# Running maximum from PSUM, four probability slots, and another share of the sums between VectorE and GpSimd

### What does this kernel compute?

```python
def _gat_layer(x, W, adj):
    proj = x @ W
    Wh, Ws = jnp.split(proj, 2, axis=-1)
    scores = Wh @ Ws.T
    a = jax.nn.softmax(scores, axis=-1) * adj
    out = a @ Wh
    out = out + x
    return jax.nn.leaky_relu(out, NEG_SLOPE)

x = _layernorm(x + L0(x, adj))        # L0: the layer above, twice
x = _layernorm(x + L1(x, adj))        # L1, L2, L3: graph layers
x = _layernorm(x + L2(x, adj))
x = _layernorm(x + L3(x, adj))
```

### What does the change do?

- `chunk_max` reads the unit's scores from PSUM instead of from the copy in SBUF; only the first unit of a group is read from the copy. `keep_scores` waits for that maximum before it copies.
- The probabilities and their low parts have 4 slots instead of 2. `shift` runs three units ahead instead of two and waits for `attend` of the unit four before; `hi` keeps two slots.
- VectorE's list in a step becomes: `lo`, `add_up`, `chunk_max`, `shift`, then row work. GpSimd's list stays: `add_up` of its units, then the mask.
- GpSimd sums units 2 and 5 of each 8 in layer 1 and 1, 3, 5 in layer 2 (before: 1, 3, 5 and 1, 2, 3, 5, 6); VectorE sums the others.
- Scores run 11 units ahead instead of 10; the order at the ends of the groups and between the layers is changed to suit.

```diff
-    LEADS = 10
+    LEADS = 11
+    SLOTS = 4
...
-        return p in ((1, 3, 5) if l == 0 else (1, 2, 3, 5, 6))
+        return p in ((2, 5) if l == 0 else (1, 3, 5))
...
         def keep_scores(u):
             act.wait_ge(s_wide, nth(WIDE, f"S{u}"))
+            ge(act, s_max, maxima(u))
             ge(act, s_sub, u - PAIRS + 1)
...
-            dve.wait_ge(s_taken, nth(WIDE, f"S{u}"))
+            dve.wait_ge(s_wide, nth(WIDE, f"S{u}"))
             if p == 1:
+                dve.wait_ge(s_taken, nth(WIDE, f"S{u - 1}"))
                 ge(dve, s_bc, G)
                 first = sT[0]
             else:
                 dve.wait_ge(s_max, maxima(u - 1))
                 first = rmax
-            nc.vector.tensor_tensor(rmax[:, :, :], first[:, :, :], sT[p][:, :, :], ALU.max).then_inc(s_max, 1)
+            nc.vector.tensor_tensor(rmax[:, :, :], wide[WIDE.index(f"S{u}") % 2].rearrange("p (a n) -> p a n", a=2),
+                                    first[:, :, :], ALU.max).then_inc(s_max, 1)
...
         def shift(u):
...
-            ge(dve, s_hi, u - 1)
-            ge(dve, s_lo, u - 1)
-            nc.vector.tensor_tensor(prob[u % 2][:, :, :], sT[u % PAIRS][:, :, :],
+            ge(dve, s_att, u - SLOTS + 1)
+            nc.vector.tensor_tensor(prob[u % SLOTS][:, :, :], sT[u % PAIRS][:, :, :],
                                     ob0[:, None, :].broadcast_to([P, 2, CH]), ALU.subtract).then_inc(s_sub, 1)
...
         for s in range(UNITS):            # vector, the core of a step
...
-            if ahead and not turn:
-                shift(s + 2)
...
+            lo(s)
+            if s + 2 < UNITS and not PER - 2 <= s < PER:
                 add_up(s + 2)
...
+            if not lead and s + LEADS < UNITS:
+                chunk_max(s + LEADS)
...
+            if s + 3 < UNITS and not PER - 3 <= s < PER:
+                shift(s + 3)
...
-            if s + 1 < UNITS and s != PER - 1 and not (ahead and turn):
-                lo(s + 1)
```

More of the change, by code:

```diff
@@ L63 @@
 WIDE = ("V0_0", "G0_0", "S0", "S1", "S2", "S3", "S4", "S5", "G0_1", "S6", "S7", "V0_1", "S8", "V0_2", "S9", "G0_2",
-        "S10", "S11", "V0_3", "S12", "S13", "G0_3", *(f"S{u}" for u in range(14, 32)),
-        "G1_0", "S32", "S33", "S34", "S35", "V1_0", "S36", "S37", "G1_1",
-        "V1_1", "G1_2", "S38", "S39", "V1_2", "V1_3", "G1_3", *(f"S{u}" for u in range(40, 64)))
+        "S10", "S11", "S12", "V0_3", "S13", "S14", "G0_3", *(f"S{u}" for u in range(15, 32)),
+        "G1_0", "S32", "S33", "S34", "S35", "V1_0", "S36", "G1_1", "S37",
+        "V1_1", "G1_2", "V1_2", "S38", "S39", "V1_3", "G1_3", *(f"S{u}" for u in range(40, 64)))
 WIDE_SPLIT = tuple(name for name in WIDE if name[0] != "S")
-NARROW = ("s0", "x0", "x1", "x2", "s1", "x3", "x4", "x5", "x6", "s2", "x7", "x8", "x9", "x10", "x11", "s3",
[2 rows of a table removed]
+NARROW = ("s0", "x0", "x1", "x2", "x3", "s1", "x4", "x5", "x6", "x7", "s2", "x8", "x9", "x10", "x11", "s3",
[2 rows of a table added]
           "t11", "p11", "t12", "t13", "p12", "t14", "p13", "t15", "p14", "p15")
@@ L227, in quick_program @@
         wg_raw = [sb(f"gat_weight_raw{l}", [P, KT, 2 * D], F32, staged) for l in range(LAYERS)]
+        wt_l = [sb(f"gat_weight_turned_lo{l}", [P, 2, KT, D], F32R, staged) for l in range(LAYERS)]
         wt_h = [sb(f"gat_weight_turned_hi{l}", [P, 2, KT, D], F32R, staged) for l in range(LAYERS)]
-        wt_l = [sb(f"gat_weight_turned_lo{l}", [P, 2, KT, D], F32R, staged) for l in range(LAYERS)]
-    prob = [sb(f"probabilities{u}", [P, 2, CH], F32, early) for u in range(2)]
+    with ExitStack() as in_place:
+        prob = [sb(f"probabilities{r}", [P, 2, CH], F32, in_place) for r in range(SLOTS)]
+    pl = [sb(f"probabilities_lo{r}", [P, 2, CH], F32R, early) for r in range(SLOTS)]
     ph = [sb(f"probabilities_hi{u}", [P, 2, CH], F32R, early) for u in range(2)]
-    pl = [sb(f"probabilities_lo{u}", [P, 2, CH], F32R, early) for u in range(2)]
     rmax = sb("running_max", [P, 2, CH], F32, early)
@@ L419, in rows_due @@
         if l == 0:
-            if g in (0, 1) and i % 2 == 0:
-                return g * TPC + i // 2
+            if g in (0, 1) and i in (0, 2, 3, 4):
+                return g * TPC + (0, 2, 3, 4).index(i)
             if g == 2 and i < TPC:
@@ L640, in mask_unit @@
             tiles = slice(2 * (u % 2), 2 * (u % 2) + 2)
-            nc.gpsimd.tensor_tensor(prob[u % 2][:, :, :], prob[u % 2][:, :, :], mask[n % 3][:, tiles, :],
+            nc.gpsimd.tensor_tensor(prob[u % SLOTS][:, :, :], prob[u % SLOTS][:, :, :], mask[n % 3][:, tiles, :],
                                     ALU.mult).then_inc(s_msk, 1)
@@ L736, in exp @@
             act.wait_ge(s_sub, u + 1)
-            nc.scalar.activation(prob[u % 2][:, :, :], prob[u % 2][:, :, :], ACT.Exp).then_inc(s_exp, 1)
+            nc.scalar.activation(prob[u % SLOTS][:, :, :], prob[u % SLOTS][:, :, :], ACT.Exp).then_inc(s_exp, 1)
         def hi(u):
@@ L741, in hi @@
             ge(act, s_att, u - 1)
-            if u == 0:
-                act.wait_ge(s_m, 2)
-            copy(ph[u % 2][:, :, :], prob[u % 2][:, :, :]).then_inc(s_hi, 1)
+            if u < 2:
+                act.wait_ge(s_m, u + 1)
+            copy(ph[u % 2][:, :, :], prob[u % SLOTS][:, :, :]).then_inc(s_hi, 1)
         def cast(t):
@@ L817, in scalar @@
         cast(4)
+        exp(0)
         values(0, 1)
-        exp(0)
         keep_scores(8)
+        exp(1)
         values(0, 2)
         cast(5)
-        exp(1)
         keep_scores(9)
         hi(0)
+        exp(2)
         queries(0, 2)
+        keep_scores(10)
         cast(6)
@@ L831, in scalar @@
             l = s // PER
[L832 to L856, removed]
+            lead = PER - LEADS <= s < PER
+            turned, before_it = rows_projected_in(s), rows_projected_in(s - 1)
             if s == PER:
@@ L860, in scalar @@
                 values(1, 1)
+                rows_hi(NT - 4)
                 queries(1, 2)
-                for t in range(NT - TPC, NT):
-                    rows_hi(t)
+                rows_hi(NT - 3)
+                rows_hi(NT - 2)
+                values(1, 2)
+                rows_hi(NT - 1)
                 keep_scores(38)
                 keep_scores(39)
-                values(1, 2)
                 values(1, 3)
+                exp(32)
                 queries(1, 3)
-                exp(32)
                 keep_scores(40)
@@ L873, in scalar @@
                 hi(32)
+                exp(34)
+                keep_scores(42)
                 act.wait_ge(s_w1raw, 16)
-                act.wait_ge(s_wide, nth(WIDE, "G1_3"))
                 copy(w1h[:, :, :], w1_raw[:, :, :]).then_inc(s_w1h, 1)
-            turned, before_it = rows_projected_in(s), rows_projected_in(s - 1)
+            if s % PAIRS == 0 and s % PER:
+                keep_out(G - 1)
             if before_it is not None and before_it % TPC:
                 n_moving(before_it)
[L880 to L891, removed]
+            if turned is not None and turned % TPC < 1:
                 n_hi(turned)
@@ L894, in scalar @@
                 rows_hi(rows_turned_in(s))
-            if s % PAIRS != PAIRS - 2 or s + 2 >= UNITS:
-                if s + 1 < UNITS:
-                    hi(s + 1)
+            if s + 1 < UNITS and s != PER - 1:
+                hi(s + 1)
+            if s + 3 < UNITS and not PER - 3 <= s < PER:
+                exp(s + 3)
+            if turned is not None and turned % TPC >= 1:
+                n_hi(turned)
+            if not lead and s + LEADS < UNITS:
+                keep_scores(s + LEADS)
+            elif s == 21:
+                queries(1, 0)
+            elif 22 <= s <= 25:
+                keep_scores(s + 10)
+            elif s == 26:
+                values(1, 0)
+            elif s == 27:
+                keep_scores(36)
+            elif s == 28:
+                queries(1, 1)
+            elif s == 29:
+                keep_scores(37)
             if turned is not None and turned % TPC == 0:
@@ L903, in scalar @@
                 queries(0, 3)
+            if s == 4:
+                next_weights()
             if s % 2 and s < 19:
                 cast((s + 13) // 2)
-            if s == 4:
-                next_weights()
             if s == 19:
@@ L911, in scalar @@
                 exp_table()
-            if s == 20:
-                check(0)
-            if l and s % 2 == 0 and (s - 20) // 2 < NT:
+            if s >= 20 and s % 2 == 0 and (s - 20) // 2 < NT:
                 check((s - 20) // 2)
@@ L1114, in shift @@
             dve.wait_ge(s_bc, u // PAIRS + 1)
-            if u < 2:
+            if u < LAYERS:
                 dve.wait_ge(s_wt, u + 1)
-            ge(dve, s_hi, u - 1)
-            ge(dve, s_lo, u - 1)
-            nc.vector.tensor_tensor(prob[u % 2][:, :, :], sT[u % PAIRS][:, :, :],
+            elif u < 2 * LAYERS:
+                dve.wait_ge(s_m, u - LAYERS + 1)
+            ge(dve, s_att, u - SLOTS + 1)
```

(181 more changed lines are left out.)

6 lines of the change are left out of this document (2 added, 4 removed), and 4 rows, old and new, of the table NARROW.

### What does the profiler show before the change?

One profiled execution on the slowest core, in us unless ns is written; L12 is line 12 of the kernel. 1 busy time (PEld: TensorE's weight loads), 2 busy tenths in 40 slices (PEclk: granted clock), 3 DMA queues, 4 the chain that ended last, 5 costly groups with the idle time before them and its releaser, 6 DMA issues.

```text
span 930.4 us, 11421 instructions
## 1 busy us (share of the span) xinstructions
PE 750.4 (81%) x4130; PEld 645.7 (69%) x4130; DVE 666.6 (72%) x926; ACT 386.2 (42%) x523; POOL 296.7 (32%) x187
## 2 busy tenths in 40 slices
PE   7997868778777788887867778567658999999995
PEld 6876757667667676776756667457646777888984
DVE  3458877886886773677788788779756776787545
ACT  3564535445446552444435554444432324122111
POOL 0015324424423520345344245353706610000400
PEclk9999988988989898988888899788889999999998
DMA  6564633432433240033223241152336822121002
GB/s 214 193 208 131 162 110 91 158 113 92 118 87 117 76 142 6 1 90 112 70 81 101 79 130 35 35 128 68 93 75 130 177 86 86 57 68 35 1 30 66
DMA packets 129984, 89.63 MB, mean 96 GB/s; under 512 B 102912, under 2 KB 123264, under 8 KB 125824
## 3 DMA queue, kind: packets, MB, share of 16 engines
q1 hardware_dynamic: 129920, 88.82, 33.5%
HBM read 46.86 MB, written 16.78 MB: 68 GB/s over the span
## 4 chain that ended last, share of the span: by engine, by line
PE 40%; DVE 32%; issue 16%; ACT 9%; DMA 2%; DVEq 0%; SPq 0%; ACTq 0%; POOL 0%; POOLq 0%
PE scores L1637 29%; DVE probabilities_lo L1053 11%; DVE probabilities L1119 7%; PE outputs L1637 6%; DVE running_max L1097 5%; ACT scores_kept L693 3%; ACT probabilities L737 3%; PE narrow L1637 2%; PE narrow L1647 2%; DMA adjacency_row<-in_adj 1%; DVE keep L1177 1%; DVE keep L1163 1%; DVE zb L1158 1%; ACT adjacency_row L693 1%; DVE running_sum L1132 1%
## 5 line engine op out<-in xcount | busy, mean ns | idle before, releaser
L1637 PE MATMUL outputs<-values,probabilities_hi 128*128 128x256 f32 x1024 | 221.9, 317 | 81.9 <-DVE probabilities_lo L1053 63.0
L641 POOL TENSOR_TENSOR probabilities<-probabilities,mask 128x1024 f32<-128x1024 f32 x64 | 163.9, 2560 | 294.0 <-DVE running_sum L1128 158.2
L1637 PEld LDWEIGHTS outputs<-values,probabilities_hi 128*128 128x128 f32 x1024 | 186.0, 222 | 97.5 <-DVE probabilities_lo L1053 75.8
L737 ACT ACTIVATE probabilities<-probabilities 128x1024 f32<-128x1024 f32 x64 | 67.8, 1059 | 235.1 <-DVE probabilities L1119 235.1
L1637 PE MATMUL outputs<-values,probabilities_lo 128*128 128x256 f32 x512 | 159.2, 311 | 0.0
L1097 DVE TENSOR_TENSOR running_max<-running_max,scores_kept 128x1024 f32<-128x1024 f32 x48 | 109.4, 2279 | 50.8 <-ACT scores_kept L693 50.8
L1637 PE MATMUL scores<-pm,adjr 128*128 128x512 f32 x512 | 133.7, 402 | 2.3 <-DVE zb L1447 1.4
L1053 DVE TENSOR_TENSOR probabilities_lo<-probabilities,probabilities_hi 128x1024 fp32r<-128x1024 f32 x64 | 131.2, 2050 | 4.3 <-ACT probabilities_hi L693 4.3
L630 POOL TENSOR_TENSOR running_sum<-running_sum,probabilities 128x1024 f32<-128x1024 f32 x32 | 76.6, 2395 | 116.5 <-ACT probabilities L737 116.5
L1637 PEld LDWEIGHTS outputs<-values,probabilities_lo 128*128 128x128 f32 x512 | 113.5, 222 | 0.0
L1637 PEld LDWEIGHTS scores<-pm,adjr 128*128 128x128 f32 x512 | 92.6, 189 | 20.6 <-DVE zb L1447 1.9
(11 more groups left out here) (184 smaller groups left out, 1058.9 us busy)
## 6 DMA issues: line engine op xcount, KB each, us to landing
adjacency_row<-in_adj SPq DMA_DIRECT2D x32, 1024.0 KB, 5.5
adjacency_halves<-adjacency_row SPq DMA_DIRECT2D x16, 512.0 KB, 3.2
features_scratch<-xs SPq DMA_DIRECT2D x32, 128.0 KB, 1.9
xres<-features_scratch SPq DMA_DIRECT2D x32, 128.0 KB, 2.1
keep<-in_x SPq DMA_DIRECT2D x4, 512.0 KB, 8.9
xres<-in_x SPq DMA_DIRECT2D x16, 128.0 KB, 2.0
self_term_scratch<-rst SPq DMA_DIRECT2D x16, 128.0 KB, 1.7
rin<-self_term_scratch SPq DMA_DIRECT2D x16, 128.0 KB, 2.2
```

The lines of the kernel that those rows point to most:

```text
L641: nc.gpsimd.tensor_tensor(prob[u % 2][:, :, :], prob[u % 2][:, :, :], mask[n % 3][:, tiles, :], ALU.mult).then_inc(s_msk, 1)
L737: nc.scalar.activation(prob[u % 2][:, :, :], prob[u % 2][:, :, :], ACT.Exp).then_inc(s_exp, 1)
L1637: return nc.tensor.matmul(o, l, r, start=start, stop=stop)
```

### How long did it take before?

| What | Value |
| --- | --- |
| time, median of 3 runs | 932.93 us |
| the profiled execution's own time / its span | 932.28 us / 930.4 us |
| TensorE / VectorE / ScalarE / GpSimd busy, whole span | 81% / 72% / 42% / 32% |
| 100 to 700 us (nearly all of the units): TensorE busy | 448.3 us of 600 |
| 100 to 700 us: VectorE busy | 456.2 us of 600 |
| 100 to 700 us: granted TensorE clock | 0.84 to 0.90 |
| 700 to 930 us (graph layers): TensorE busy, granted clock | 216.7 us of 230, 0.98 |
| 100 to 700 us: TensorE waits for `lo` ahead of `attend` | 57.5 us, 28 times |
| GpSimd: 64 masks / 32 sums | 163.9 / 76.6 us, mean 2560 / 2395 ns |
| chain that ended last: TensorE / VectorE / issue / ScalarE | 40% / 32% / 16% / 9% |

### What was expected?

The prediction took VectorE to set the pace in the attention stage. Its terms, 57 + 48 - 15 - 25 = 65 us of VectorE's time, were counted as 60 us: 933 - 60 = 873 us, range 825 to 912 us.

### What happened to the run time?

New time over old: 0.902, so faster.

The kernel takes 844.25 us (median of 4 runs, 837.17 to 848.27) against 934.07 us for the kernel before, run beside it. The ratio is 0.902, with a 95% interval of 0.895 to 0.909: about 90 us less. The prediction was 873 us, with a range of 825 to 912 us; the time lies inside, and the gain is half as large again as the 60 us forecast.

What follows compares the result with a forecast made beforehand.

Steps and rivals of the forecast that it cites:

- the 60 us forecast: Whole kernel: of 65 us less VectorE time, 60 us counted as gain, some being lost at group ends and between layers.
- 65 us less work for VectorE: VectorE in the attention stage: 57 + 48 - 15 - 25 = 65 us of its time saved.
- VectorE sets the pace, and steps with operands in SBUF stand still while GpSimd works, steps that read PSUM don't.: Attention stage: VectorE busy 456 of 600 us; steps with all operands in SBUF seem to stand still while GpSimd works.
- Maxima: 57 us less.: VectorE, attention stage: 45 maxima become PSUM readers and fall from 2.49 to about 1.22 us, 57 us less.
- Low parts: up to 48 us less, because they come before the sum that releases the mask.: VectorE, attention stage: most of 61 low parts fall from 2.00 to about 1.22 us, up to 48 us less.
- Twelve more sums: 15 us.: VectorE, attention stage: twelve more sums at 1.225 us each cost 15 us.
- 25 us given back to collisions with GpSimd's sums.: VectorE, attention stage: the 20 sums left to GpSimd still hold some low parts or sums, taking 25 us back.
- The deeper ring lets units flow without waiting for one another.: Attention stage: a deeper ring frees units from waiting for one another, so VectorE's 65 us lies on the path nearly whole.
- Nearly all of VectorE's gain lies on the path, and TensorE's clock rises.: Attention stage: 60 of 65 us come off the time; TensorE pauses less and its clock, 0.84 to 0.90, should rise.
- Slower, if the copy's new wait held the score banks.: Copy waiting for the maximum keeps score banks filled, TensorE stands: 948 us; chance 0.05 for slower by over 1%.

### Why the gain came, and why it was larger than predicted

**Main cause.** The running maximum no longer reads the scores' copy in SBUF. With the rest of the change kept and the maximum put back to that copy, the kernel took 920.0 us instead of 844.3: 76 us of the gain. It acts in two ways. First, VectorE need not wait for the copy, which stood behind the exponential in ScalarE's list (2.04 us most times): with the maximum still read from SBUF, but one unit later so that the copy was mostly made, the kernel took 876.9 us, 43 us less. Second, a maximum with a PSUM operand doesn't stand still beside GpSimd, and with it other steps of VectorE do so less: from 876.9 to 844.3 us, the last 33, VectorE's busy time falls by 52.7 us, 25.6 of it in the maxima. Two things blur this division. The run that put the maximum back also had to swap it with the shift, which was not timed by itself, so the 76 and the 43 us hold what that swap costs: VectorE waited 104.7 us for copies there, 58.1 in the kernel before. And 22.9 us of that wait were left in the run one unit later, so the 33 us may hold some of it.

**The PSUM read needs a list that fits it.** Alone in the kernel before, it brought 34 us (901.5 us), since the copy then waited for the maximum, the high parts for the copy, and the low parts 69.4 us for them. With the high parts also moved ahead of the copy in ScalarE's list it was 868.0 us. The last 24 us come with the rest of the change, among it low parts first in VectorE's list, the shift three units ahead and four slots: the mean of the low parts falls from 1979 to 1406 ns. Which of these gives how much was not tried; GpSimd's smaller share of the sums gives nothing that the runs can show.

**Why more than forecast.** The forecast counted 65 us less work for VectorE; it became 97.4 less, above all because collisions with GpSimd took back about 10 us instead of 25 and row steps, which were not counted, became 12.4 us shorter.

Point by point:

- *VectorE sets the pace, and steps with operands in SBUF stand still while GpSimd works, steps that read PSUM don't.* Right, but half of the rule. Beside a mask a maximum took 3.16 us from SBUF and 1.22 with a PSUM operand. What was not seen is that the one that starts second stands still: with the low parts placed behind the sum that releases the mask, they started 0.25 us ahead of the mask in one step and took 1.22 us, and the mask took 2.97 instead of 2.15. The Trainium skill, "SBUF — State Buffer", section "Who interferes with whom", says that a VectorE instruction with two SBUF inputs contends with a GpSimd instruction that reads SBUF, that the later one blocks until the first is done, and that one with at most one SBUF input, outside its 2-port performance modes, does not contend; the traces agree, with 3.16 us against 1.22, and with the mask's 2.97 against 2.15.
- *Maxima: 57 us less.* The size was right: 55.8 us in the stage (111.9 us for 45 to 56.1 for 46), 59.7 over the whole run. But it was only the stretched time. The 53.4 us that VectorE waited for copies in front of those 45 maxima (41.6 and 11.8 us) were put at nothing, and the runs show that this wait bears on the time (920.0 us with it, 876.9 with most of it gone). VectorE's idle time as a whole did not fall with it, 263.8 us before and 274.1 after, as it now waits for TensorE's scores instead.
- *Low parts: up to 48 us less, because they come before the sum that releases the mask.* The size was about right, 41.3 us less over the run, but that place is not needed: with the low parts behind that sum the kernel took 846.1 us, the same, and their mean was 1350 ns instead of 1406. There they started just ahead of the mask, and the mask stood still.
- *Twelve more sums: 15 us.* 14.5 us. As a trade against GpSimd's time it came to nothing: with the old shares the kernel took 842.8 us.
- *25 us given back to collisions with GpSimd's sums.* This is the step that was mis-sized. The low parts fell short of the forecast 48 us by 6.7, and the step that adds the two halves of a group's sum became 3.2 us longer, so about 10 us were given back. Row steps became 12.4 us shorter, which was not counted (the residual's addition fell from 1151 to 556 ns, the normed rows from 801 to 621). VectorE's busy time fell by 97.4 us instead of 65.
- *The deeper ring lets units flow without waiting for one another.* Not borne out as the main reason. In the kernel before the shift waited 13.6 us in the stage, and 10.2 of those for the group maximum's broadcast, so the wait for a free slot was small; and with two slots kept, the maximum read from PSUM and the high parts ahead of the copy, the kernel took 868.0 us, 67 us less than before. The slots also allow the new order, and what they give by themselves stays open, within the last 24 us.
- *Nearly all of VectorE's gain lies on the path, and TensorE's clock rises.* The sizes came out so: 87.1 us of span for 97.4 of VectorE, TensorE's idle time down by 60 us and its busy time by 27, with the granted clock at 0.944 instead of 0.910. As a rule it does not hold, so there is luck in it. With the PSUM read alone VectorE was busy 78 us less and 34 us came off; with the maximum read from the copy one unit later it was busy 18 us longer than with the read in the unit's own step, and the time was 43 us less. What VectorE waits for counts as well as how long it works. Whether the clock rose only because the pauses shrank was not tried apart.
- *Slower, if the copy's new wait held the score banks.* This did not come. In the run with the PSUM read alone the copy's wait hit the high parts behind it, and the low parts waited 69.4 us for them. TensorE's scores waited 0.8 us for copies in that run and 0.5 in the kernel after.

### What carries over to other kernels?

Where VectorE and GpSimd work side by side, count a VectorE step's mean against the same step's shortest time; here what lay above was mostly standing still, and an operand in PSUM, or a place in the list where GpSimd comes second and has time to spare, takes it away from VectorE. Read in the same row what the step waits for: reading PSUM directly also removes the wait for the copy, and here that was worth at least as much as the shorter steps (43 and 33 us, divided as well as these runs can). When a copy gets a new wait, look at what stands behind it in its engine's list before counting the gain.

### What did the runs show of the hardware that was not expected?

The time in which a step stands still is recorded as busy, on either engine. In the kernel before, VectorE was 72% busy, and about 113 of its 667 us were of this kind by an estimate from two groups alone: 56 maxima at 2288 ns and 64 low parts at 2050, against 1220 ns each (128.1 + 131.2 - 120 x 1.22). On GpSimd the same mask had a mean of 2187 ns in the kernel after and 2712 with two lines of VectorE's list swapped, and the total time did not change by more than the runs scatter (844.3 and 846.1 us).
